# A wavelet pyramid behind a group norm: the variance matmul, the root and one scaling moved forward, two mean matmuls started earlier

### What does this kernel compute?

```
def _gn(v, G=16, eps=1e-5):            # group norm, 2 channels in a group
    g = v.reshape(B_, G, C_ // G, H_, W_)
    m = jnp.mean(g, axis=(2, 3, 4), keepdims=True)
    s = jnp.var(g, axis=(2, 3, 4), keepdims=True)
    return ((g - m) / jnp.sqrt(s + eps)).reshape(v.shape)

def _wavelet_pyramid(x, levels=3):     # K = outer([.25,.5,.25], [.25,.5,.25])
    result = x
    for level in range(levels):
        sh, sw = (H // 2 ** level, W // 2 ** level)
        approx = conv_general_dilated(result[:, :, :sh, :sw], K, 'SAME')
        down = approx[:, :, ::2, ::2]
        result = result.at[:, :, :sh // 2, :sw // 2].set(down)
    return result

x = x + _wavelet_pyramid(_gn(x))
```

### Which lines change?

Three streams are put in another order; no instruction is added or taken away, and DVE's, POOL's and SyncE's streams stay as they are. On PE `variance` is called inside `level1`, between the last matmul but one and the last, and `mean` waits only for DVE's first pass before its first two matmuls. The wait for the second pass stands before the third matmul, the one that reads `hsum`. On ACT `scale_beside` and `root` come before `evacuate1`.

```
@@ mean(base, u)
-                pe.wait_ge(h1_ready, base + u + 1)
+
+                pe.wait_ge(h1_part, base + u + 1)
                 if later(base, u, 1):
                     pe.wait_ge(negm_ready, base + u)
                 dst = mean_ps[:, 0:ROWS]
                 nc.tensor.matmul(dst, mean_w[:], h1[:, b, :, 0], start=True, stop=False)
                 nc.tensor.matmul(dst, mean_w[:], rows(u)[:, :, W - 1], start=False, stop=False)
+                pe.wait_ge(h1_ready, base + u + 1)
                 nc.tensor.matmul(mean_ps[:, 0:1], mean_w[:], hsum[:, b:b + 1], start=False,
                                  stop=True).then_inc(mean_ready, 1)
@@ level1(base, u)
                 nc.tensor.matmul(even_b, mid, av[:, 1], start=False, stop=True)
+                variance(base, u)
                 nc.tensor.matmul(odd_b, nxt, av[:, 1], start=False, stop=True).then_inc(l1_ps_ready, 1)
@@ step(lap, u) of PE
                 if exists(base, u):
                     level1(base, u)
-                    variance(base, u)
@@ step(lap, u) of ACT
                 if make:
                     moments(base, u)
-                    evacuate1(base, u)
-                    root(base, u)
                 if done:
                     scale_beside(base, u - LAG)
+                if make:
+                    root(base, u)
+                    evacuate1(base, u)
+                if done:
                     scale_bottom(base, u - LAG)
                     evacuate2(base, u - LAG)
```

### What does the profiler show before the change?

One profiled execution on the slowest core, in us unless ns is written; L12 is line 12 of the kernel. 1 busy time (PEld: TensorE's weight loads), 2 busy tenths in 40 slices (PEclk: granted clock), 3 DMA queues, 4 the chain that ended last, 5 costly groups with the idle time before them and its releaser, 6 DMA issues.

```text
span 1375.9 us, 18859 instructions
## 1 busy us (share of the span) xinstructions
PE 1229.0 (89%) x5632; PEld 692.5 (50%) x5632; DVE 1077.1 (78%) x1280; ACT 1138.6 (83%) x1282; POOL 598.7 (44%) x1316
## 2 busy tenths in 40 slices
PE   4989998998999899989989998999899899989997
PEld 1555455455545554554555455555545554555554
DVE  4787877878787878778787878787787878787874
ACT  3888888888888888888888888888888888888886
POOL 4444444444444444444444444444444444444442
PEclk9999999999999999999999999999999999999999
DMA  9799999999999999999999999999999999999976
GB/s 382 300 401 398 401 395 401 399 398 401 398 403 394 403 398 399 397 401 398 397 401 400 402 394 402 400 399 398 401 400 397 401 399 400 397 400 398 400 316 244
DMA packets 139280, 537.08 MB, mean 390 GB/s; under 512 B 8192, under 2 KB 8192, under 8 KB 139264
## 3 DMA queue, kind: packets, MB, share of 16 engines
q1 hardware_dynamic: 139264, 536.90, 99.6%
HBM read 268.44 MB, written 268.44 MB: 390 GB/s over the span
## 4 chain that ended last, share of the span: by engine, by line
PE 60%; DVE 23%; ACT 9%; issue 7%; DMA 1%; ACTq 0%; DVEq 0%; SPq 0%
DVE h L315 20%; PE l_ps L362 9%; PE l_ps L361 8%; PE l_ps L369 8%; PE l_ps L365 8%; PE l_ps L367 8%; ACT l L450 6%; PE l_ps L397 4%; PE mean_ps L346 4%; PE l_ps L398 2%; PE mean_ps L347 2%; PE l_ps L399 2%; PE l_ps L400 2%; PE mean_ps L348 2%; ACT std L458 2%
## 5 line engine op out<-in xcount | busy, mean ns | idle before, releaser
L438 ACT ACTIVATE squares<-xs,negm 128x4096 bf16<-128x4096 f32 x128 | 475.0, 3711 | 4.2
L256 POOL TENSOR_TENSOR l<-l,col_fix 128x4 f32<-128x4 f32 x128 | 28.3, 221 | 688.4 <-ACT l L450 688.4
L309 DVE SCALAR_TENSOR_TENSOR h<-xs 128x2048 f32<-128x2048 f32 x128 | 293.7, 2295 | 12.2 <-DMA xs<-x_dram 8.3
L315 DVE SCALAR_TENSOR_TENSOR h<-xs,h 128x2040 f32<-128x2040 f32 x128 | 291.0, 2274 | 0.0
L223 POOL TENSOR_TENSOR newt<-r 128x1 f32<-128x1 f32 x128 | 270.5, 2113 | 37.1 <-DVE ve L274 37.1
L477 ACT ACTIVATE xs<-xs,negmr,r_plus 128x2048 f32<-128x2048 f32 x128 | 268.0, 2094 | 0.0
L449 ACT ACTIVATE l<-l_ps,negm_e 128x512 f32<-128x512 f32 x128 | 87.9, 687 | 190.3 <-PE l_ps L369 190.3
L296 DVE SCALAR_TENSOR_TENSOR xs<-l_ps,r,xs 64x256 f32<-64x256 f32 x256 | 123.0, 480 | 109.6 <-PE l_ps L400 107.8
L346 PE MATMUL mean_ps<-h,mean_w 128*128 128x8 f32 x256 | 50.1, 268 | 138.1 <-DVE h L315 138.1
L321 DVE SCALAR_TENSOR_TENSOR a<-h 128x1024 f32<-128x1024 f32 x128 | 157.0, 1227 | 4.4
L472 ACT ACTIVATE xs<-xs,negmr,r_plus 128x1024 f32<-128x1024 f32 x128 | 159.7, 1247 | 0.0
(11 more groups left out here) (83 smaller groups left out, 2300.6 us busy)
## 6 DMA issues: line engine op xcount, KB each, us to landing
xs<-x_dram SPq DMA_DIRECT2D x256, 1024.0 KB, 10.4
y_dram<-xs SPq DMA_DIRECT2D x256, 1024.0 KB, 7.3
```

Source lines behind the costliest of these rows:

```text
L309: nc.vector.scalar_tensor_tensor(h1[:, b], v[:, :, 0:W:2], 2.0, v[:, :, 1:W:2], ALU.mult, ALU.add).then_inc(h1_part, 1)
L315: nc.vector.scalar_tensor_tensor(h1[:, b, :, 1:W1], v[:, :, 1:W - 2:2], 1.0, h1[:, b, :, 1:W1], ALU.mult, ALU.add, accum_out=hsum[:, b:b + ...
L438: nc.scalar.activation(squares[:], xs[:, u % SLOTS, :], ACT.Square, bias=negm[:, b:b + 1], accum_out=sumsq[:, b:b + 1]).then_inc(sumsq_rea ...
```

### What were the times without the change?

| | |
|---|---|
| median of 3 runs | 1376.59 us |
| the profiled execution | 1377.61 us, its span 1375.9 us |
| busy: PE, ACT, DVE, POOL | 1229.0 (89%), 1138.6 (83%), 1077.1 (78%), 598.7 us (44%) |
| moved from and to HBM | 268.44 MB and 268.44 MB, 390 GB/s over the span |
| granted TensorE clock, mean | 0.996 |

### What was predicted before the run?

An engine ring of 10.50 us per group bound the kernel; the change would make it queue-bound: 60.3 (start) + 1246.1 (transfers) + 2.8 (ending) + 1.2 (early dips) = 1310.4, stated as 1313 us, range 1298 to 1358.

### Did it help?

Faster: a run takes 5.0% less time than it did.

The changed kernel takes 1307.86 us (median of 4 runs, 1306.04 to 1310.22), the kernel before 1377.38 in the same comparison (4 runs, 1376.27 to 1378.63). The ratio is 0.9496, interval 0.9478 to 0.9514: 5.0% faster. The forecast was 1313, range 1298 to 1358.

The account below looks back on a forecast made before the run.

Parts of the forecast that it names:

- The ring: Waits from PE to ACT to DVE and back to PE in every group, said to set the step of 10.50 us.
- What the engines allow: Step of the changed kernel without the queue: 9.56 us by the loop PE, ACT, PE through level 2's evacuation.
- the dip: Transfer rate falling once per group, 284 GB/s for 1.5 us, after loads are issued; said to close with a faster-issuing kernel.
- stays at 399: Rival: the dip belongs to the turn from stores to loads, 399 GB/s is all, 1355 us; chance 0.14.
- a full queue is slower: Rival: dips at both turns of a group, 10.8 to 11.6 us each, 1392 to 1490 us; chance 0.07.
- The rate: Pace of the full queue, taken as 414 GB/s, 10.13 us per group; 1246.1 us for 515.9 MB.
- The start: Fill before the queue is busy without end: group 2's first store at about 59.4 us, data flowing at 60.3.
- The end: Queue kept full through the last six groups' 12 stores, then an ending of 2.8 us behind the last transfer.
- The lead: Loads ready 21 us ahead of DVE, used up at 10.13 - 9.56 per group after some 37 groups.
- What would show it: Signs: DVE waiting for loads, load issues near 2.5 us, two waits shrunk to a tenth, above 410 GB/s from 80 us.
- A hidden wait: Rival: a wait counted as hidden costs 0.7 to 0.9 us more per step, 1339 to 1364 us; chance 0.12.
- The page's 425 GB/s: Documented rate for a 16 MB load: 9.87 us per group, kernel near 1280 us; chance 0.02.

Follow-up runs that it names:

- e1: The kernel before with only the mean's wait split, so that just its third matmul waits for DVE's second pass: 1376.17 us, 0.1% less.
- e1 to e4: Kernel before with the mean's split alone 1376.17 us, variance's place alone 1520.07, ACT's order alone 1309.75; changed kernel without the mean's split 1307.50.
- e4: The changed kernel with the mean's wait as before (variance's place and ACT's order stay changed): 1307.50 us.
- e6: All loads and stores in the changed kernel's order on the same queue, no work on the other engines: 1284.49 us.

### Why was the prediction right?

*The ring.* The prediction named a ring through PE, ACT and DVE as what sets the step. e1 says otherwise: the path through DVE was only nearly as long, and the loop through ACT alone set the 10.50 us. This did no harm, since the 9.56 was added up along that loop, and the change shortens both.

*What the engines allow.* Right. Forecast 9.56 us, measured 9.68. Piece by piece: L400 to the evacuation 300.52 - (304.09 - 9.68) = 6.11 where 5.65 + 0.33 = 5.98 was said, both evacuations 1.15 (1.16), scale_bottom 1.99 (1.99), L467 to L400 0.43 (0.43). So the whole difference is in the first piece, on PE. The variance in front of level 1's last matmul is not it: 299.41 - 299.09 = 0.32 us, where 0.33 was taken.

*Who makes the gain.* The prediction costed three edits together. e1 to e4 say what it left open: ACT's order, of the root and the scaling together, carries it. The mean's wait, whose going I counted as 1.1 us of PE idle, goes by itself once DVE's second pass starts earlier, and e4 loses nothing.

*The queue as the next bound, and the dip.* Right in kind. The dip is there in the first two groups with loads and then gone while the queue is full (I allowed three). In e6, where every load stands in a full queue and stores and loads still take turns, no slice from the fourth to the 39th is below 420. So the dip does not come from the turn from stores to loads, and the rivals "stays at 399" and "a full queue is slower" are both out. That it comes from a load reached too soon behind its issue fits all of this, and is not shown by itself.

*The rate.* 414 GB/s was my term, drawn from windows of 408 to 419. It is no single rate: 420 up to about 650 us and 410 after. What comes out as forecast is the pace of the loads, 10.14 us per group against 10.13, and that is luck: I took it for the rate of the whole queue, which was higher, and knew nothing of one DMA engine that falls behind. Averaged the way the sum does it, from 53.0 us (below) to 1308.5 - 2.8, the rate is 515.9 MB / 1252.7 us = 412. "Above 410 in every slice from 80 us" therefore failed in several of the second half (406, 408, 386, 401, 402) and in the last.

*The start.* This term was mis-sized. I let two steps of the fill become 0.7 us shorter each and put group 2's first store at 59.4; it was issued at 52.11. The fill has its own waits, DVE 8.0 us for the first root before and 4.4 now, and the new order shortens them by more than a steady step: 60.3 should have been 52.11 + 0.9 = 53.0, or 7.3 us less.

*The end.* "The queue is kept full to the end" failed. After the lead is spent, the engines run at the loads' heels: the last load is complete at 1277.7 us, its group still has to go through all engines, and from 1282.09 on SyncE's issues are short again. The last slice has 290 GB/s. Against 410 that is (1 - 290 / 410) x 32.7 = 9.6 us, of which 2.8 stood in my sum; 7 us more. The early start pays for it: that the sum of 1310.4 met a span of 1308.5 within 2 us is the luck of these two errors of opposite sign.

*The lead.* Used up after about 37 groups, I said, from 21 us at 0.57 a group. It was 19.4 us at group 8 and lost 10.14 - 9.68 = 0.46 a group, so it lasts 42 more groups, to about group 50, as read.

*What would show it.* DVE waits for the load in 80 groups; load issues take 2.26 us each (4.52 / 2), near the 2.5 said; DVE's wait for the root fell to 4%. PE's wait for the second pass did not shrink to a tenth: 74 waits, 48.2 us, where it was 138.1, since DVE itself is late once it waits for loads. That costs nothing there.

*The other rivals.* A hidden wait: the two slacks of 0.4 us held, and the step is 9.68 and not 10.2. The page's 425 GB/s (the Trainium skill, DMA: Bandwidth & Descriptors, section Bandwidth): 421 is what the full queue gives, 1% below it, so it was nearer than my 414 for the transfers alone: near 1280 by the page, 1284.49 measured. The kernel took 23 us more with the engines at work as well. The 358 GB/s of the same section I read too strictly: a note there gives it as each core's part when both cores of a pair stream, and here one core ran.

### What carries over to other kernels?

Where an engine stands waiting for one input, fill the gap with work whose inputs are there, and put a small operation that another engine waits for ahead of the bulk work, even at the price of a short wait: here a scaling of 1.13 us and a root of 0.26 us, moved together ahead of two evacuations, were worth 5%. Moving the root's producer alone, with the root left where it was, cost 10%, more than half of it by the clock. Before you name what bounds a step, add up each closed loop: by the estimate above two of them differed here by 0.15 us (10.50 and 10.35). Read the next bound before you add up a gain: take the rate between the dips, not the mean, and ask whether a dip would survive a full queue. When an engine bound and a transfer bound lie close together (1267 and 1284 here), do not count on either floor (it was 1308), and look at the fill and the drain one by one, since a changed order acts there by its own sizes.

### What did the runs show of the hardware?

- One queue of 1 MB loads and stores moved 421 GB/s on one core for 1.2 ms when nothing else ran, and 420 beside the kernel up to about 650 us.
- Where the queue was short (a store landed 7.3 us after its issue, in the kernel before), its rate fell once per group to 284 GB/s for 1.5 us, 3.0 to 4.5 us behind the issue of the loads. In the queue that was always full (e6) no slice in mid-run lay below 420.
- One of the 16 DMA engines fell behind the others by about 0.17 us per group of 4.2 MB beside this kernel (spread of the reports 5.4 us in group 20, 12.1 in group 60), and not with transfers alone (5.4 and 6.0). Its lag sets when a load counts as complete. From a spread of 13 to 14 us on it no longer grew, and the queue as a whole moved 410 GB/s instead of 420.
- With TensorE idle 1.17 us ahead of the mean in a step, where it was 0.94 in the kernel before, the granted clock was 0.84 in two of five windows of 11 us (mean of the run 0.940), and each fall lengthened a step by about 1.65 us, 85 us in all. That the idle time is the cause is not shown.
